# Two PSUM banks change hands: h keeps one bank per layer, and the products that VectorE subtracts itself move into the freed pair

### Which function is being tuned?

```
e = stack([tbl_f[ids[:, f]] for f in range(32)], axis=1)      # 512 x 32 x 16, gathered rows
x0, h = e, e
for i in range(3):                                            # 128 outputs each
    z = (x0[:, :, None, :] * h[:, None, :, :]).reshape(B, F * G, E)
    y = relu(einsum('oc,bce->boe', W[i], z) + b[i][None, :, None])
    x_keep, h = (y[:, :64], y[:, 64:]) if i != 2 else (y, y)
    xs.append(x_keep)
t = concat([sum(concat(xs, axis=1), axis=2), dense_ctx], axis=1)   # 512 x 272
t = maximum(t @ W_top1 + b_top1, 0); t = maximum(t @ W_top2 + b_top2, 0)
return t @ W_top3
```

### What does the change do?

h of each layer keeps one bank instead of two, so relu waits until all eight products of the tile just before have read it. The call that makes h of layer 1 moves from place 8 to place 15 of its round. The two banks that come free form `z_psum`, one slot of 128x1024, in which VectorE puts z of the groups in `BY_DVE`; ScalarE and VectorE read it there. zl still goes to its slot in SBUF.

```diff
-RELU_AT = {0: (-1, 8), 1: (1, 0), 2: (2, 3)}
+RELU_AT = {0: (-1, 15), 1: (1, 0), 2: (2, 3)}
...
-        h = {1: [bank("h1a"), bank("h1b")], 2: [bank("h2a"), bank("h2b")]}
+        h = {1: bank("h1"), 2: bank("h2")}
+        z_psum = ctx.enter_context(nc.psum_tensor("z_psum", [P, GC, N], F32))
...
         def z_of(layer, t, g):
+            if (layer, g) in BY_DVE:
+                return z_psum[:, :, :]
             return z[:, POS[layer, t, g] % Z_SLOTS, :, :]
...
-                if t >= 2:
-                    act.wait_ge(s_z, POS[layer + 1, t - 2, GROUPS - 1] + 1)
+                if t:
+                    act.wait_ge(s_z, POS[layer + 1, t - 1, GROUPS - 1] + 1)
                 for half in (slice(0, HALF), slice(HALF, P)):
-                    act.activation(h[layer + 1][t % 2][half, :], y[layer][passed, :], ACT.Relu,
+                    act.activation(h[layer + 1][half, :], y[layer][passed, :], ACT.Relu,
                                    bias=bias[passed, layer:layer + 1]).then_inc(s_h[layer + 1], 1)
...
+                if (layer, g) in BY_DVE and COUNT_ZL[layer, t, g] > 1:
+                    dve.wait_ge(s_zl_dve, COUNT_ZL[layer, t, g] - 1)
...
-                    one = h[layer][t % 2][:, :]
+                    one = h[layer][:, :]
```

### Where does the old version spend its time?

How to read it: one execution, slowest core, us unless ns; L and a number is a source line. 1 busy time by engine, 2 the same in 40 slices (tenths; PEclk the granted TensorE clock), 3 DMA queues, 4 the chain that set the end, 5 groups by cost and what they waited for, 6 DMA issues and landing times.

```text
span 578.1 us, 5133 instructions
## 1 busy us (share of the span) xinstructions
PE 497.1 (86%) x1664; PEld 301.9 (52%) x1664; DVE 508.8 (88%) x410; ACT 264.3 (46%) x319; POOL 427.5 (74%) x240
## 2 busy tenths in 40 slices
PE   0044698989989899999999899999899999999896
PEld 0012345555555556665555456666456567566454
DVE  0225679999999999999999999999999999998890
ACT  2011444544636454546446364646264465644421
POOL 5773039897988989897979889898979674757430
PEclk9995989999999999999999899999999999999979
DMA  8699734484756664566647475667458484250000
GB/s 274 171 330 336 187 101 151 179 247 170 223 181 161 246 171 165 200 194 228 199 170 220 184 207 202 148 197 231 153 175 252 171 233 168 78 213 1 0 2 0
DMA packets 33965, 102.86 MB, mean 178 GB/s; under 512 B 6257, under 2 KB 18801, under 8 KB 23570
## 3 DMA queue, kind: packets, MB, share of 16 engines
q1 hardware_dynamic: 29842, 101.47, 54.5%
q0 software_dynamic: 4096, 1.06, 1.6%
HBM read 97.26 MB, written 5.24 MB: 177 GB/s over the span
## 4 chain that ended last, share of the span: by engine, by line
DVE 59%; issue 15%; PE 14%; DMA 4%; POOL 3%; ACT 2%; DVEq 1%; SPq 1%; ACTq 0%
DVE z L404 46%; DVE zl L418 7%; PE y L487 7%; POOL xg L296 3%; PE y L499 2%; PE y L480 2%; PE y L481 2%; DVE zrest L413 2%; DVE sum L426 1%; DVE xy L408 1%; DVE sum L434 1%; ACT zh L326 1%; DMA xs<-xx 1%; DMA xx<-xg 1%; DMA xg<-in_table,idx 1%
## 5 line engine op out<-in xcount | busy, mean ns | idle before, releaser
L303 POOL TENSOR_TENSOR zl<-z,zh 128x1024 fp32r<-128x1024 f32 x107 | 261.8, 2450 | 105.8 <-ACT zh L326 104.9
L487 PE MATMUL y<-z,w_whole 128*128 128x512 f32 x512 | 251.7, 621 | 66.6 <-DVE z L404 66.3
L326 ACT ACTIVATE zh<-z 128x1024 fp32r<-128x1024 f32 x160 | 169.0, 1059 | 186.5 <-DVE z L404 182.2
L296 POOL DMA_INDIRECT xg<-in_table,idx x128 | 165.1, 1290 | 26.4 <-issue 23.0
L487 PEld LDWEIGHTS y<-z,w_whole 128*128 128x128 f32 x512 | 98.1, 197 | 157.7 <-issue 118.7
L418 DVE TENSOR_TENSOR zl<-z,zh 128x1024 fp32r<-128x1024 f32 x53 | 136.6, 2577 | 10.2 <-ACT zh L326 10.2
L480 PE MATMUL y<-zh,w_hi 128*128 128x512 f32 x320 | 134.4, 420 | 6.0 <-ACT zh L326 5.3
L499 PE MATMUL y<-zl,w_hi 128*128 128x512 f32 x320 | 131.6, 501 | 3.0 <-POOL zl L303 3.0
L481 PE MATMUL y<-zh,w_lo 128*128 128x512 f32 x320 | 126.2, 394 | 0.0
L499 PEld LDWEIGHTS y<-zl,w_hi 128*128 128x128 f32 x320 | 60.7, 192 | 52.6 <-issue 38.5
L480 PEld LDWEIGHTS y<-zh,w_hi 128*128 128x128 f32 x320 | 60.5, 189 | 34.8 <-ACT zh L326 13.6
(11 more groups left out here) (32 smaller groups left out, 152.2 us busy)
## 6 DMA issues: line engine op xcount, KB each, us to landing
xb<-xx SPq DMA_DIRECT2D x64, 1024.0 KB, 5.3
xs<-xx SPq DMA_DIRECT2D x64, 256.0 KB, 6.1
xy<-xx SPq DMA_DIRECT2D x16, 512.0 KB, 4.1
xx<-xg SPq DMA_DIRECT2D x32, 128.0 KB, 2.0
xg<-in_table,idx POOLq DMA_INDIRECT x128, 4.7
z<-in_w_split SPq DMA_DIRECT2D x1, 1280.0 KB, 6.7
wt<-in_wt SPq DMA_DIRECT2D x2, 512.0 KB, 8.8
xx<-xg SPq DMA_DIRECT2D x32, 32.0 KB, 1.8
```

The lines of the kernel that those rows point to most:

```text
L296: pool.indirect_dma_start(xg[:, t % X_SLOTS, i * E:(i + 1) * E], None, t_["table"], bass.IndirectOffsetOnAxis(ap=idx[:, t * GATHERS + i:t ...
L303: pool.tensor_tensor(zl_of(layer, t, g), z_of(layer, t, g), zh_of(layer, t, g).bitcast(F32), ALU.subtract).then_inc(s_zl_pool, 1)
L326: act.activation(zh_of(layer, t, g), z_of(layer, t, g), ACT.Copy).then_inc(s_zh, 1)
L487: step = pe.matmul(acc, w_whole[:, n, j, :], zs[:, j, :], start=g == 0 and j == 0, stop=ends and j == GC - 1)
```

### How fast was the old version?

| | before |
|---|---|
| time, median of 3 runs | 580.72 us (580.0 to 580.85) |
| profiled execution: its time, its span | 579.87 us, 578.1 us |
| VectorE busy | 508.8 us, 88% |
| TensorE matmul busy | 497.1 us, 86% |
| GpSimd busy | 427.5 us, 74% |
| ScalarE busy | 264.3 us, 46% |
| from 300 to 540 us: VectorE, TensorE, ScalarE, GpSimd busy | 237.17, 231.43, 122.72, 190.32 us of 240 |
| chain that ended last | VectorE 59%, TensorE 14%, issue 15% |
| all that TensorE waited for VectorE's z (L404) | 66.3 us, 20 times, longest 30.3 us |

### Faster or slower?

The kernel now needs 4.9% less time.

| | before | after |
|---|---|---|
| time, median | 580.79 us (580.0 to 581.94) | 552.38 us (551.7 to 554.15) |
| ratio, 95% interval | | 0.9514 (0.9485 to 0.9544) |
| profiled span | 578.1 us | 549.9 us |
| VectorE busy | 508.8 us | 438.4 us |
| TensorE matmul busy | 497.1 us | 486.4 us |

A forecast was written before the change was run, and what follows sets the result against it. The prediction took VectorE to bound the steady rounds, busy 237 of 240 us. It summed 580.7 - 65.6 (subtractions) + 28 (relu's wait) = 543 us, plus a few for TensorE: 545 us, from 535 to 560 us.

The forecast's parts named there:

- The saving on the subtraction: VectorE's 48 subtractions of the three groups, with z in PSUM: 2.577 to about 1.21 us each, 65.6 us less.
- its strongest rival: VectorE's subtraction stays slow as zh and zl stay in SBUF, relu still costs 28 us: 609 us; slower 0.04.
- No price for z in PSUM: VectorE writing z to PSUM and ScalarE reading it there were expected to cost nothing extra.
- The relu's wait costs 28 us in 14 rounds: Layer 0's relu, ahead of group 6's rounding, idles VectorE about 2 us in some 14 rounds: 28 us lost.
- TensorE is near but caps little, a few microseconds: TensorE, some 28 us a round against VectorE's about 28 + 2, adds a few microseconds: 543 becomes 545 us.
- The count of 28 us a round: TensorE's matmuls in a round: 32 at about 0.43 us and 61 at 0.23 us, some 28 us.
- The total: Time of the whole kernel after the change: 545 us, from 535 to 560 us, chance 0.94 for faster.

### Why the time fell, and where the prediction was right and wrong

**The main cause.** The kernel fell from 580.79 to 552.38 us because 48 subtractions of VectorE no longer wait for GpSimd. With z and zh both in SBUF they took 1220 to 3700 ns; with z in PSUM every one takes 1214 to 1226 ns, and the 53 subtractions in all went from 136.6 to 64.8 us. That GpSimd was the cause, and not the place of the data as such, is shown by a run that moved nothing: with z left in SBUF and GpSimd's own subtraction cut from 1024 to 128 columns, VectorE's subtraction averaged 1224 ns and the kernel took 544.3 us. The 53 subtractions again took 64.8 us in all. (This run is some 35 us faster, and not all of it need be the subtraction's, as TensorE gets GpSimd's results sooner too.) The rest of the change brings nothing: with h's single banks and the relu's new place but z left in SBUF the kernel took 592.2 us, so that moving z to PSUM is worth 40 us on top of it.

How the wait looks in the trace of the kernel before (start us, us):

```profile
316.75 3.68 DVE L418 TENSOR_TENSOR zl<-z,zh 128x1024 fp32r<-128x1024 f32 x1
...
316.95 2.39 POOL L303 TENSOR_TENSOR zl<-z,zh 128x1024 fp32r<-128x1024 f32 x1
...
319.51 1.76 POOL L296 DMA_INDIRECT xg<-in_table,idx  x1 [0.16 <-issue]
```

GpSimd ends at 319.34 and VectorE at 320.43, 1.09 us later: the subtraction stood still and then ran at its normal pace. It is no single case: 45 of the 53 subtractions in that trace end 1.08 to 1.09 us after a subtraction of GpSimd, and the other eight take 1.22 to 1.23 us. The Trainium skill, "SBUF — State Buffer", section "Who interferes with whom", says that a VectorE instruction with two SBUF inputs contends with a GpSimd instruction that reads SBUF, as its second input comes through a read interface that the two share; the section "SBUF: two separate sides" says of the engine that comes second that it "fully blocks". This trace agrees, as 3.68 is 2.59 us of waiting and 1.09 us of work, and no slower work throughout.

**The saving on the subtraction: right in kind, a little small.** The prediction took GpSimd, working in SBUF at the same time, as the most likely cause, and the runs bear it out; its strongest rival, that the subtraction stays slow because zh and zl stay in SBUF, did not come true. The saving was put at 48 x (2577 - 1210) ns = 65.6 us. The mean of 2577 ns was over all 53, and five of these run before GpSimd has any subtraction to do and took 1.22 us all along. The 48 averaged (136.6 - 6.1) / 48 = 2.72 us, and the busy time fell by 71.8 us.

**No price for z in PSUM: right.** VectorE writes it in 1223 ns (1213 to SBUF), and ScalarE reads it in 1019 ns (1058 from SBUF).

**The relu's wait costs 28 us in 14 rounds: the step that failed.** The prediction let VectorE idle 2 us a round, as ScalarE's three relu calls now come ahead of the rounding of group 6, and added all of it to the time. The idle time was forecast well: 1.83 us before the subtraction, and 29.6 us more waiting for the rounding in all (10.2 to 39.8 us). It was not time of the kernel. With the relu of layer 0 put behind that rounding the kernel took 550.45 us, ratio 0.948 (0.9439 to 0.9521) against 0.9514 (0.9485 to 0.9544), and even with 96 matmuls fewer the same move changed nothing (545.27 against 544.26 us). VectorE got rid of 23.6 us of waiting for the rounding and gave 20.9 us back in layer 0's products, which have both inputs in SBUF: without the relu's wait they arrive while GpSimd is still subtracting, and their mean goes from 1326 to 1979 ns. In the kernel as changed, too, the first of these products ends 1.09 us after GpSimd's last subtraction in ten rounds (in one of them GpSimd ended at 161.58 us, and the product, started at 161.06, at 162.67): GpSimd set this moment, and the relu's wait lay in front of it. Where VectorE is the floor, the wait costs about 0.8 us in each of the 14 rounds, and not 2: the kernel that took 592.2 us, with h's single banks and the relu's new place alone, was 11.4 us slower than the one before, ratio 1.0175 (1.0119 to 1.0231), since the new wait of 25.0 us took 13.4 us off the wait for GpSimd.

**TensorE is near but caps little, a few microseconds: the other step that failed, far too small.** The count of 28 us a round was right for a plain round, which is 27.76 us. It left out the dense layers, which add some 6 us of TensorE every fourth round, so that four rounds take 33.75 + 28.52 + 2 x 27.76 = 117.8 us, 29.4 us each. From about 217 us to the last rounds TensorE had no gap, and the chain that ended last went from 14% to 59% TensorE. With 96 matmuls, 21.9 us, left out the kernel took 544.26 us: 8.1 us of them came through. How much TensorE caps can be estimated from the run that moved nothing and cut GpSimd to 128 columns, as TensorE did all its matmuls there without a gap from about 100 to 510 us: 544.3 us. Without the relu's 28 us the prediction's sum would have been 580.7 - 65.6 = 515.1 us, so TensorE holds some 29 us above it, and not a few.

**What held back the rest.** Until about 217 us a plain round takes 28.74 us, above TensorE's 27.76 us. With GpSimd's subtraction cut to 128 columns in the kernel before, those rounds take 27.76 us. With the relu moved and 96 matmuls left out the kernel took 545.27 us, and with GpSimd's subtraction cut as well 528.37 us. So the second floor is a loop: GpSimd's subtractions and gathers are 25.8 of the 28.74 us, its last subtraction holds up layer 0's products, and its first subtraction of the next round waits 1.48 us for the product and the rounding behind them. By the 544.3 us of TensorE's floor this loop is worth some 8 of the 552.38 us, an estimate, since the run that cut GpSimd down alone had two banks for each h. Of the 71.8 us taken from VectorE's subtractions, 28 arrive; 42.2 us became idle time of VectorE, behind TensorE and this loop, and 1.4 us went to layer 0's products.

**The total was right for partly wrong reasons.** 545 us, from 535 to 560, was forecast and 552.38 us measured. That it came so near is luck: the 28 us booked for the relu stood in for a gain really capped by TensorE (dense layers included) and by the GpSimd loop.

### What carries over to other kernels?

When an instruction of VectorE with both inputs in SBUF shows a wide spread (here 1220 to 3700 ns), lay GpSimd's timeline beside it. If the long ones end a fixed time after GpSimd's do, put one input in PSUM or shorten GpSimd's instruction; either took the 53 subtractions from 136.6 to 64.8 us here. And before an idle gap of an engine is booked as a loss, count the other engines' work over a whole period, rare stages included: here two floors stood a microsecond apart (27.76 and 28.74 us a round), and closing the gap only moved the wait.

### What had not been expected of the hardware

- A VectorE instruction recorded as starting first still lost to GpSimd: 316.75 against 316.95 us, and it ended 1.09 us after GpSimd. Eleven subtractions of the kernel before did so, each recorded 0.2 us ahead of GpSimd. The recorded start does not tell which of the two engines will wait.
- The wait seems to go both ways. GpSimd's gather issue takes 0.96 us elsewhere in that stretch and 1.76 us at 319.51 us, while VectorE's subtraction has its turn until 320.43 us. Its mean went from 1290 to 1099 ns with the change, and GpSimd's busy time from 427.5 to 397.4 us, though its work stayed the same. That the gather waits for VectorE is read from these times; no run here isolates it.
